# Attention and mixture-of-experts block: masks as whole-array products, activations written to SBUF by ScalarE, and the order of the fills

### What does this kernel compute?

```python
x = x + tanh(g_xattn) * attention(layernorm(x), ctx, ctx, mask)   # 16 heads, d_k = 8
# scores = q k^T / sqrt(8); where(mask == 0, -1e9); softmax; weighted values; out projection
xf = layernorm(x)
scores = softmax(xf @ gate_w.T); idx = top_k(scores + gate_b, 2); rw = scores at idx, else 0
h  = silu((xf @ w1[e] + b1[e]) * (xf @ w3[e] + b3[e]))            # e = 0..7, and the shared expert
y  = sum_e rw[:, e] * (h @ w2[e] + b2[e]);  z = the shared expert, weight 1
x  = x + tanh(g_ffn) * (y + z)
```

### What does the change do?

ScalarE writes the activations of the two unrouted tiles of each chunk straight into the SBUF tile that is cut afterwards; the copy and the multiply of VectorE for them go, and the routing rows of the biases are loaded into that tile. The ring of hidden tiles has three slots and one of its own for the last tile, three instead of two last tiles are cut by VectorE, and the copy of z3 of the very last tile stands behind a SiLU. The mask is added by two 128x128 products instead of four 64x64 ones, so the swapped copy of the mask and its transfers go. The fill of pair k waits for the rows of maxima of the odd batch of pair k-2. Five routing steps of VectorE move behind a later row maximum.

```diff
-HID_SLOTS = 2
+HID_SLOTS = 3
-LATE_TILES = 2
+LATE_TILES = 3
...
             def fill_stack(k):
...
                 need(sp, s_shifted, 4 * (k - STACK_RING + 1))
+
+                need(sp, s_c_row[1], 32 * (k - 1))
                 for n in (3, 2, 1):
...
-            def swap_mask(k):
-                sp.wait_ge(s_mask, k + 1)
-                for a in (0, 64):
-                    sp.dma_start(mask_swap[a:a + 64, k % MASK_RING], mask_add[64 - a:128 - a, k % MASK_RING])\
-                        .then_inc(s_swap[k % MASK_RING], 16)
...
             def add_mask(o, b, way):
-
-                for g, held in ((0, mask_add), (1, mask_swap)):
-                    for a in (0, 64):
-                        to = (a + 64 * g) % P
-                        m = held[a:a + 64, b // 2 % MASK_RING, b % 2, way * P:(way + 1) * P]
-                        pe.matmul(o[to:to + 64, g, :].rearrange("p (n k) -> p n k", n=G),
-                                  ident_bf[a:a + 64, a:a + 64],
-                                  m.rearrange("p (n k) -> p n k", n=1).broadcast_to([64, G, P]),
-                                  start=True, stop=False, skip_group_check=True)
+                m = mask_add[:, b // 2 % MASK_RING, b % 2, way * P:(way + 1) * P]
+                for g in range(2):
+                    pe.matmul(o[:, g, :].rearrange("p (n k) -> p n k", n=G), ident_bf[:],
+                              m.rearrange("p (n k) -> p n k", n=1).broadcast_to([P, G, P]),
+                              start=True, stop=False, skip_group_check=True)
...
             def silu(n):
                 act_e.wait_ge(s_z, n + 1)
-                if n % TILES == TILES - 1:
-                    need(act_e, s_hid, n - TILES + 1)
                 k = REST if n % TILES == TILES - 1 else P
-                act_e.activation(act_of(n)[0:k], z[0:k, n % Z_RING], ACT.Silu).then_inc(s_act, 1)
+                if is_weighed(n):
+                    o = z1_bank[n % Z_RING]
+                else:
+
+                    if k == P:
+                        act_e.wait_ge(s_hid_lo, n - HID_SLOTS + 1)
+                    else:
+                        act_e.wait_ge(s_rest, 1)
+                        need(act_e, s_hid_lo, n - TILES + 1)
+                    o = hid_of(n)
+                act_e.activation(o[0:k], z[0:k, n % Z_RING], ACT.Silu).then_inc(s_act, 1)
...
             for n in range(ALL_TILES + 2):
                 behind_attention(n)
-                if 2 <= n < ALL_TILES:
+                if 2 <= n < ALL_TILES - 1:
                     copy_z3(n)
                 if 1 <= n <= ALL_TILES:
                     silu(n - 1)
+                if n == ALL_TILES - 1:
+                    copy_z3(n)
...
                 if j == 6:
-                    route(0, 13, 22)
+                    route(0, 13, 17)
...
                 if j == 5:
                     route(0, 2, 7)
+                if j == 6:
+                    route(0, 18, 22)
...
-                if m == SHARED_TILE:
-                    dve.tensor_copy(hid[:, k], act_of(n)).then_inc(s_hid, 1)
-                else:
-                    rows_m = weight_rows[:, routed(n) % WEIGHT_RING] if m < SHARED_TILE else last_rows[:]
-                    dve.scalar_tensor_tensor(hid[:, k], act_of(n), ecols_sb[:, 2, m:m + 1], rows_m,
-                                             ALU.add, ALU.mult).then_inc(s_hid, 1)
+                m = n % TILES
+                dve.scalar_tensor_tensor(hid_of(n), z1_bank[n % Z_RING], ecols_sb[:, 2, m:m + 1],
+                                         weight_rows[:, routed(n) % WEIGHT_RING], ALU.add, ALU.mult).then_inc(s_hid, 1)
...
-                if n:
+                if is_weighed(n - 1):
                     weigh(n - 1)
```

More of the change, by code:

```diff
@@ L102, in build @@
         mask_add = sb("mask_add", [P, MASK_RING, 2, 2 * P], BF16)
-        mask_swap = sb("mask_swap", [P, MASK_RING, 2, 2 * P], BF16)
         stack = sb("stack", [P, STACK_RING, 2, GROUP, 2 * P], BF16)
@@ L148, in build @@
         weight_rows = sb("weight_rows", [P, WEIGHT_RING, CHUNK])
-        last_rows = sb("last_rows", [P, CHUNK])
         z3 = stack[:, 0].rearrange("p w i t -> p (w i t)").bitcast(F32).rearrange("p (k t) -> p k t", t=CHUNK)
@@ L154, in build @@
         hid = xin[:].rearrange("p k i c -> p k (i c)")
-        act_last = sb("act_last", [P, CHUNK])
         hid_hi = sb("hid_hi", [P, HID_RING, CHUNK], F32R)
@@ L171, in build @@
         s_bo = sem("s_bo")
-        s_ones = sem("s_ones")
         s_rest = sem("s_rest")
@@ L186, in build @@
         s_mask = sem("s_mask")
-        s_swap = sems("s_swap", MASK_RING)
         s_xn_t = sem("s_xn_t")
@@ L293, in stored, with is_weighed, hid_of, hid_ready @@
             return 16 * (k // 2 + 1) + (16 if k % 2 == 0 else 0)
-        def act_of(n):
-            return act_last[:] if n % TILES == TILES - 1 else z1_bank[n % Z_RING]
+        def is_weighed(n):
+            return 0 <= n and n % TILES < SHARED_TILE
+        def hid_of(n):
+            return hid[:, HID_SLOTS if n % TILES == TILES - 1 else n % HID_SLOTS]
+        def hid_ready(eng, n):
+            if is_weighed(n):
+                eng.wait_ge(s_hid, routed(n) + 1)
+            elif n >= 0:
+                eng.wait_ge(s_act, n + 1)
+        def z1_free(eng, n):
+            if is_weighed(n):
+                eng.wait_ge(s_hid, routed(n) + 1)
+            elif n >= 0:
+                eng.wait_ge(s_z, n + 1)
         def qk_of(k, w):
@@ L414, in _ @@
                     store_parts(j + 3)
-                if pair_exists(j + 3):
-                    swap_mask(j + 3)
                 if 3 <= j + 5 < PAIRS:
@@ L427, in fill_rows @@
                     c_old, m_old = divmod(r - WEIGHT_RING, SHARED_TILE)
-                    sp.wait_ge(s_hid, TILES * c_old + m_old + 1)
+                    sp.wait_ge(s_hid, SHARED_TILE * c_old + m_old + 1)
                 c, m = tile_of(n)
@@ L435, in fill_last_rows @@
             def fill_last_rows(c):
-                need(sp, s_hid, TILES * c)
-                sp.dma_start(last_rows[BIAS_ROW:BIAS_ROW + E, :], routing[:, c * CHUNK:(c + 1) * CHUNK])\
+                sp.wait_ge(s_rest, 1)
+                need(sp, s_hid_lo, TILES * c)
+                sp.dma_start(hid_of(TILES - 1)[BIAS_ROW:BIAS_ROW + E], routing[:, c * CHUNK:(c + 1) * CHUNK])\
                     .then_inc(s_last_rows, 16)
@@ L443, in store_result @@
                              x1[:, 4 * c:4 * c + 4, :]).then_inc(s_out, 16)
-            sp.wait_ge(s_ones, 1)
             for c in range(CHUNKS):
@@ L558, in _ @@
                     bias_x(2)
-                    pool.memset(last_rows[:], 1.0).then_inc(s_ones, 1)
-                    pool.memset(act_last[:], 0.0).then_inc(s_rest, 1)
                 if j == LAST_STEP:
@@ L570, in cut_hidden @@
                 need(pool, s_layer2, n - HID_RING + 1)
-                pool.tensor_tensor(hid_lo[:, n % HID_RING], hid[:, n % HID_SLOTS], hid_hi[:, n % HID_RING],
+                pool.tensor_tensor(hid_lo[:, n % HID_RING], hid_of(n), hid_hi[:, n % HID_RING],
                                    ALU.subtract).then_inc(s_hid_lo, 1)
@@ L582, in behind_attention @@
                         cut_x(k)
+            pool.wait_ge(s_v, PAIRS)
+            pool.memset(hid_of(TILES - 1), 1.0).then_inc(s_rest, 1)
             for n in range(ALL_TILES - LATE_TILES):
@@ L745, in _, with cut_hi @@
             act_e.wait_ge(s_const, N_CONST)
-            act_e.wait_ge(s_rest, 1)
             def silu(n):
                 act_e.wait_ge(s_z, n + 1)
-                if n % TILES == TILES - 1:
-                    need(act_e, s_hid, n - TILES + 1)
-                k = REST if n % TILES == TILES - 1 else P
-                act_e.activation(act_of(n)[0:k], z[0:k, n % Z_RING], ACT.Silu).then_inc(s_act, 1)
-            def cut_hi(n):
-                act_e.wait_ge(s_hid, n + 1)
+                k = REST if n % TILES == TILES - 1 else P
+                if is_weighed(n):
+                    o = z1_bank[n % Z_RING]
[7 more added lines that the diff above has]
+                act_e.activation(o[0:k], z[0:k, n % Z_RING], ACT.Silu).then_inc(s_act, 1)
+            def cut_hi(n):
+                hid_ready(act_e, n)
+                if n % TILES == TILES - 1:
+                    act_e.wait_ge(s_last_rows, 16 * (n // TILES) + 16)
                 need(act_e, s_layer2, n - HID_RING + 1)
-                act_e.activation(hid_hi[:, n % HID_RING], hid[:, n % HID_SLOTS], ACT.Copy).then_inc(s_hid_hi, 1)
+                act_e.activation(hid_hi[:, n % HID_RING], hid_of(n), ACT.Copy).then_inc(s_hid_hi, 1)
             def copy_y(c):
@@ L815, in add_of_mask @@
                 need(dve, s_shifted, 4 * (k - MASK_RING + 1))
-                need(dve, s_swap[k % MASK_RING], 32 * (k // MASK_RING))
                 dve.tensor_scalar(mask_add[:, k % MASK_RING], mask_in[:, k % 2], 0.0, MASKED,
@@ L1010, in weigh @@
             def weigh(n):
-                c, m = tile_of(n)
                 dve.wait_ge(s_act, n + 1)
```

(23 more changed lines are left out.)

### What does the profiler show before the change?

The page is one execution under the profiler, slowest core; times in us unless marked ns, Lnnn a source line. Parts: engine busy times, 40 slices in busy tenths (PEclk is TensorE's granted clock), DMA queues, the critical chain, the costliest instruction groups (busy, mean ns, idle before and its releaser), DMA issues.

```text
span 246.0 us, 5830 instructions
## 1 busy us (share of the span) xinstructions
PE 214.7 (87%) x2042; PEld 152.1 (62%) x2043; DVE 176.9 (72%) x389; ACT 166.7 (68%) x320; POOL 157.0 (64%) x209
## 2 busy tenths in 40 slices
PE   1596678895899999879999999898999999999973
PEld 0243245563676756546676788666778888888841
DVE  3755676979589788884599848799757666767662
ACT  2211255674677775749798779996888978987871
POOL 6769463867698675738539785555557666766640
PEclk9998899999999999999999999999999999999999
DMA  6536776968556544220935342042372654165101
GB/s 207 177 114 200 211 210 156 264 183 216 142 144 174 168 126 130 64 54 7 136 77 135 114 104 88 23 110 93 136 155 54 138 157 133 43 136 160 52 0 44
DMA packets 28709, 30.97 MB, mean 126 GB/s; under 512 B 4392, under 2 KB 21032, under 8 KB 28680
## 3 DMA queue, kind: packets, MB, share of 16 engines
q1 hardware_dynamic: 26896, 29.60, 44.8%
q10 hardware_dynamic: 760, 0.79, 1.1%
q0 software_dynamic: 1024, 0.21, 0.5%
HBM read 25.07 MB, written 4.26 MB: 119 GB/s over the span
## 4 chain that ended last, share of the span: by engine, by line
PE 24%; POOL 24%; issue 20%; DVE 11%; DMA 11%; ACT 4%; ACTq 2%; SPq 1%; POOLq 1%; DVEq 0%
POOL hid_lo L571 22%; DMA stack<-max_t 4%; DVE neg_max L844 4%; PE bank L1165 3%; DMA parts_scratch<-qk_parts 3%; PE score_banks L1129 3%; PE score_banks L1105 3%; DMA stack<-parts_scratch 2%; PE prob_banks L1105 2%; ACTq L324 2%; DMA xin<-xc 2%; PE prob_banks L1142 2%; SPq L375 1%; DVE qk_rest L823 1%; PE bank L1089 1%
## 5 line engine op out<-in xcount | busy, mean ns | idle before, releaser
L571 POOL TENSOR_TENSOR hid_lo<-xin,hid_hi 128x512 fp32r<-128x512 f32 x50 | 66.0, 1321 | 39.4 <-ACT hid_hi L758 38.3
L844 DVE TENSOR_REDUCE neg_max<-score_banks 128x8 f32<-128x1024 f32 x32 | 39.0, 1220 | 18.3 <-PE score_banks L1129 18.2
L624 ACT ACTIVATE probs<-prob_banks 128x1024 f32<-128x1024 f32 x32 | 32.5, 1015 | 13.4 <-PE prob_banks L1142 13.4
L512 POOL DMA_DIRECT2D stack<-max_t x32 | 19.6, 614 | 23.1 <-ACT max_t L617 23.0
L758 ACT ACTIVATE hid_hi<-xin 128x512 fp32r<-128x512 f32 x52 | 32.5, 625 | 1.5 <-DVE xin L1023 1.2
L1335 PE MATMUL bank<-hid_lo,we_hi 128*128 128x512 f32 x52 | 20.8, 401 | 1.2 <-POOL hid_lo L571 0.6
L1329 PE MATMUL bank<-hid_hi,we_hi 128*128 128x512 f32 x52 | 21.4, 411 | 0.3 <-ACT hid_hi L758 0.3
L950 DVE SCALAR_TENSOR_TENSOR stack<-score_banks,ecols_sb,stack 128x512 f32<-128x512 f32 (+1 forms) x18 | 13.4, 747 | 10.0 <-PE score_banks L1251 6.7
L1330 PE MATMUL bank<-hid_hi,we_lo 128*128 128x512 f32 x52 | 20.5, 395 | 0.0
L950 DVE SCALAR_TENSOR_TENSOR stack<-prob_banks,ecols_sb,stack 128x512 f32<-128x512 f32 (+1 forms) x17 | 12.7, 747 | 8.6 <-PE prob_banks L1251 6.2
L1105 PE MATMUL score_banks<-mask_add,ident_bf 64*64 64x512 bf16 x64 | 13.1, 404 | 5.7 <-DVE neg_max L844 5.6
(11 more groups left out here) (171 smaller groups left out, 615.2 us busy)
## 6 DMA issues: line engine op xcount, KB each, us to landing
weight_rows<-routing_scratch SPq DMA_DIRECT2D x16, 256.0 KB, 3.4
parts_scratch<-qk_parts SPq DMA_DIRECT2D x7, 384.0 KB, 3.8
stack<-parts_scratch SPq DMA_DIRECT2D x14, 192.0 KB
we_in<-experts SPq DMA_DIRECT2D x7, 312.0 KB, 4.8
xin<-xc SPq DMA_DIRECT2D x8, 256.0 KB, 4.4
mask_in<-mk SPq DMA_DIRECT2D x8, 256.0 KB, 3.1
stack<-parts_scratch SPq DMA_DIRECT2D x14, 128.0 KB
weight_rows<-routing_scratch SPq DMA_DIRECT2D x8, 224.0 KB, 3.3
```

The source lines that it names most:

```text
L571: pool.tensor_tensor(hid_lo[:, n % HID_RING], hid[:, n % HID_SLOTS], hid_hi[:, n % HID_RING], ALU.subtract).then_inc(s_hid_lo, 1)
L624: act_e.activation(probs[:, n % PROB_RING], prob_banks[:, :, :], ACT.Exp, scale=QSCALE)\
L844: dve.tensor_reduce(neg_max[:, b % 2, :, 0, G * h:G * h + G], score_banks[:, :, :].rearrange("p g (h k) -> p g h k", h=G), AX.X, ALU.max, ...
```

### How fast was the old version?

| | before |
|---|---|
| median of three runs | 248.19 us |
| profiled execution, own time | 247.83 us |
| its span in the profile | 246.0 us |
| TensorE busy | 214.7 us (87%) |
| VectorE busy | 176.9 us (72%) |
| ScalarE busy | 166.7 us (68%) |
| GpSimd busy | 157.0 us (64%) |
| TensorE busy, 40 to 60 us | 16.96 of 20 us |
| TensorE busy, 100 to 120 us | 17.80 of 20 us |
| TensorE busy, 185 to 205 us | 20.00 of 20 us |

### What was predicted before the run?

To about 120 us TensorE, VectorE and small transfers take turns; from 185 us TensorE is busy without a gap until the tail. 248.2 + 3.7 - 0.7 - 0.8 - 1.2 - 0.1 = 249.1 us, range 245.5 to 252.3 us.

### What happened to the run time?

Change in run time: +2.4%.

| | before | after |
|---|---|---|
| median of four runs | 248.61 us (247.43 to 250.23) | 252.41 us (251.94 to 255.63) |
| profiled execution, span | 246.0 us | 250.8 us |
| TensorE busy | 214.7 us | 225.6 us |
| VectorE busy | 176.9 us | 171.8 us |

The ratio is 1.0241, with a 95% interval of 1.0182 to 1.0301. It compares only the undisturbed executions with each other, so it is not the quotient of the two medians.

What follows compares the result with a forecast made beforehand.

Steps and rivals of the forecast that it cites:

- The masks' term: Between one row maximum and the next: two 128x128 products add some 0.3 us a quarter, 12 quarters from 62 us, +3.7 us.
- The fill's term: Rows of maxima land near 58 us, 3.5 us earlier, with the fill behind them; most is given back, -0.7 us.
- Later fills just fit into longer steps: Fills after the one issued at 56.37 us move 1.5 to 3 us back and just fit into longer steps.
- The routing steps: Five VectorE steps, 0.22 us apart, leave the way of a row maximum: -0.8 us.
- the tail: Last tile loses its 0.75 us multiply, the one before its copy; a third late subtraction moves to VectorE: -1.2 us.
- The swapped copies: The swap copies of the mask leave the transfer queue: -0.1 us.
- The forecast's way to a faster kernel: Wider masks disappear in waits for row maxima and transfers, early landing's 3.5 us stay: 243.5 us; over 1% faster given 0.24.
- the early landing: Rows of maxima that took 6.94 us to land should land near 58 us, 3.5 us earlier.

### Why was the prediction wrong?

The forecast was 249.1 us, within 1% of before, with a range up to 252.3 us. Measured were 252.41 us, slower by 2.4%. "The wait" below is the new wait of a pair's fill for the rows of maxima two pairs earlier; "the rest" is everything but the masks and the wait.

**The main cause: two whole-array products write each mask one behind the other, where four 64x64 products wrote it side by side.** This part alone made the kernel 2.2% slower, 252.28 us against 247.16 us. The time from the first mask of a quarter to its scores went from 0.56 to 0.96 us, it lies between one row maximum and the next, and a step of four quarters went from 11.13 us (33.40 / 3) to 12.17 us (36.51 / 3). Writing each mask twice with the old products, with every transfer left as it was, did the same (12.54 us a step, ratio 1.0331).

**The masks' term was right in kind.** The forecast had 0.3 us a quarter over 12 full quarters, +3.7 us. The 12 measured quarters show 0.26 us each (3.11 / 12) of the 0.40 us: six grew by 0.29 to 0.44 us and the six between them by 0.04 to 0.20 us. The part as a whole cost 5.1 us, with an interval from 3.2 to 7.6 us, so that its term was too small is likely and not shown. What the term left out lies ahead of 62 us, where it counted nothing: in the kernel with the wide masks alone the 15th row maximum came 3.7 us late (62.62 and 58.92 us). Some of that is the clock (0.59 from 26 to 28 us, where the full change without the wait had 1.00), and at the 16th the long landing that was gone gave part of it back.

**The fill's term had the wrong sign: this is the step that failed.** The forecast held that the rows of maxima would land 3.5 us earlier, that most would be given back, and that -0.7 us would stay. Without the wait, and with all else of the change, the kernel took 249.71 us: the wait cost 2.7 us by the medians and 3.0 us in the profiles. Three things were missed:

- The forecast looked at the one fill that stood in the long landing, and not at an earlier one that was on the critical path already. That fill started at 36.95 us, not at 35.04. Against the full change without the wait, its scores came 1.7 us later (44.12 and 42.43 us).
- TensorE stood still for 1.64 us, and the granted clock then fell to as low as 0.50 until 50 us. The two masks of the next quarter started 0.85 us apart (46.84 and 47.69 us), where they started 0.44 us apart without the wait. This took the loss from 1.7 to 3.0 us at the 10th row maximum (49.12 and 46.11 us). The forecast had no term for the clock.
- The 6.94 us landing was no standing cost that the wait removed. In the full change without the wait, no rows of maxima issued between 48 and 62 us took longer than 3.5 us to land. So the 2.6 us that came back there are not the wait's.

**"Later fills just fit into longer steps" was right, and for the reason given.** From the 17th to the 29th row maximum the full change takes 36.51 us with the wait and 36.46 us without. Alone, beside steps of 11.1 us, the wait closed a loop of 11.4 to 14.6 us through the rows' landing, the issues and the landing of the fill, and the scores; the kernel took 260.56 us, and its profile has a mean granted clock of 0.945. The wide masks make the steps 12.2 us long, and in the full change TensorE waits for one fill only between 40 and 130 us, 1.6 us; taking them alone out of the full change gave nothing back (259.19 us, ratio 1.0395). The parts of this change therefore do not add up: the wait costs 2.7 us beside the wide masks and 13.4 us in the old kernel (260.56 - 247.16). That the masks are the main cause holds for the kernel before with the parts added in this order.

**The routing steps and the tail were judged about rightly.** From the 30th to the 31st row maximum, where the five routing steps of VectorE stood, the kernel before took 4.20 us and the wide masks alone 4.14 us, the full change 3.04 us with the wait and 3.05 us without: 1.1 us, forecast 0.8. The tail took 7.00 us before and 5.76 us after: 1.2 us, as forecast. Between the full change without the wait (249.71 us) and the wide masks alone (252.28 us) lie 2.6 us by the medians, but 4.9 us between the two profiles. Of these, 2.2 us lie ahead of the 17th row maximum, where the low clock of the start lasts longer in the kernel with the wide masks alone (0.59 and 1.00 from 26 to 28 us); that the rest of the change gives them back is not shown. The rest was never timed alone.

**One term was missing.** From the 29th to the 30th row maximum the kernel before took 3.33 us and the kernel after 4.44 us, while the quarters at the same place of the three steps ahead grew by 0.04 to 0.15 us. So about 1 us (an estimate from these rows) goes to one small VectorE instruction that took 2.11 instead of 0.19 us; the last section shows it. It eats most of what the routing steps gave: from the 29th to the 32nd the change still costs 0.47 us.

**The swapped copies** were priced at -0.1 us. A kernel without them and otherwise as before took 247.13 us against 248.28 us, an interval that reaches from 0.7% faster to no difference.

Put one on the other, the parts are +5.1 us for the masks, +2.7 for the wait and -2.6 for the rest, where the forecast had +3.7, -0.7 and -2.1. They add up to 252.41 - 247.16 = 5.25 us because each is the difference of two neighbouring medians, which is no check of them; in the first comparison the kernel before had 248.61 us.

The forecast's way to a faster kernel, 243.5 us, does not follow from its own terms: 248.2 - 3.5 - 0.8 - 1.2 - 0.1 is 242.6 us. Neither of its conditions came about: the wide masks did not vanish in waits, and the early landing was not the wait's.

What stays open: why the wait costs 5.4 us ahead of the 17th row maximum beside masks written twice, and only 3.0 us in the full change. The clock would have to be held by itself to tell, and that was not tried. The old masks in the full change without the wait were not tried either.

### What carries over to other kernels?

Four quarter-array products that start together cost here what one whole-array product costs: with each mask written twice, groups of four start 0.22 us apart, and the whole-array products take 0.43 us for two. Before making them whole, see whether the gap they fill lies between two steps of a chain, and read it as a start-to-start time in the timeline. A wait that orders one transfer behind another closes a loop: add up the loop from the rows (landing, issues, landing, compute) and compare it with the time of a step, because what does not fit is paid in every step, and again where TensorE's clock is down behind the idle time. One long landing in one profile can be a meeting of transfers that another part of the same change may move away by itself; it should not be booked as a gain before a second timing shows it.

### What did the hardware show unexpectedly?

A VectorE instruction of 0.19 us can take 2.7 us. One small combination of two SBUF tiles is short in the kernel before (102.13 us, 0.19 us), where GpSimd's next tensor operation starts 0.75 us later. In the kernel after GpSimd's starts 0.45 us later, and the two overlap (timeline: start us, us, engine, line, operation):

```profile
107.48 2.11 DVE L941 SCALAR_TENSOR_TENSOR r_bias<-r_sel,r_bias 128x32 f32<-128x32 f32 x1
...
107.93 1.52 POOL L511 TENSOR_TENSOR we_lo<-we_in,we_hi 128x624 fp32r<-128x624 f32 x1
...
110.12 1.22 DVE L861 TENSOR_REDUCE neg_max<-score_banks 128x8 f32<-128x1024 f32 x1
```

The VectorE instruction ends at 109.59 us, 0.14 us behind GpSimd's operation (107.93 + 1.52 = 109.45 us). In the kernel with the wide masks alone it took 2.70 us and ended at 109.34 us, 0.07 us behind GpSimd's second operation (108.54 + 0.73 us). So it goes in all ten profiles. In the seven in which GpSimd's operation starts 0.38 to 0.45 us behind the start of this instruction, it took 2.08 to 2.70 us. In the three in which GpSimd's starts 0.62 to 0.75 us behind, it took 0.19 us.

The Trainium skill (SBUF — State Buffer, SBUF: two separate sides) says that a VectorE operation with two SBUF inputs and a GpSimd operation that reads SBUF lock each other out for a whole instruction, and that the one that starts first gets the ports. These rows agree that one of the two is held up until the other ends. By the starts in the profile it is the first one, VectorE's, that is held up, and there the measurement decides. No run moved one of the two instructions alone, so the cause is not shown.

TensorE's granted clock went down after it had worked 0.48 us of 2 us (the kernel after, from 42 us), none and then 1.16 us of 2 us (the kernel before with the wait alone, from 70 us), and 0.68 us of 2 us (each mask written twice and the wait, from 114 us). The last of these dips, from 116 to 126 us, took ten microseconds to end although TensorE was busy without a gap from 118 us on. But in the kernel before it stood still for 3.06 us from 58.9 us on, and the clock stayed at 1.00, so the length of one gap alone does not tell.
